# A pairwise-interaction tower: GpSimd's gathers one group ahead, pairs rounded on ScalarE, and layer 0's last chunk in two passes

**Trace summary.** The page is one execution under the profiler, slowest core; times in us unless marked ns, Lnnn a source line. Parts: engine busy times, 40 slices in busy tenths (PEclk is TensorE's granted clock), DMA queues, the critical chain, the costliest instruction groups (busy, mean ns, idle before and its releaser), DMA issues.

```text
span 665.4 us, 11940 instructions
## 1 busy us (share of the span) xinstructions
PE 629.3 (95%) x2825; PEld 497.2 (75%) x2825; DVE 532.4 (80%) x1198; ACT 499.9 (75%) x1601; POOL 497.2 (75%) x463
## 2 busy tenths in 40 slices
PE   0768979999999999999999999999999999999998
PEld 0345758787878878787879878787879788787767
DVE  1772958999895698999896798999895898989950
ACT  3163858888885688888885798888885798888951
POOL 6868898888888898888888888888888869450000
PEclk9996979999999999999999999999999999999999
DMA  7438440321303040312213050402213040000000
GB/s 235 131 86 267 131 116 18 82 53 30 105 10 124 5 129 2 77 56 58 76 11 122 5 129 3 111 21 69 65 27 107 2 129 2 0 1 0 1 0 1
DMA packets 51623, 43.20 MB, mean 65 GB/s; under 512 B 36953, under 2 KB 40588, under 8 KB 51437
## 3 DMA queue, kind: packets, MB, share of 16 engines
q1 hardware_dynamic: 46081, 40.22, 21.3%
q0 software_dynamic: 5120, 1.29, 2.2%
q10 hardware_dynamic: 364, 1.12, 0.5%
HBM read 40.67 MB, written 1.94 MB: 64 GB/s over the span
## 4 chain that ended last, share of the span: by engine, by line
PE 70%; POOL 15%; issue 5%; POOLq 0%; ACT 0%
PE bank L567 17%; PE bank L569 16%; PE bank L568 16%; POOL emb L407 6%; PE g_ps L590 5%; POOL pairs L264 5%; PE g_ps L580 4%; PE x_ps L528 2%; PE x_ps L529 2%; PE x_ps L530 2%; POOL pair_low L447 2%; POOL pair_high L445 2%; PE x_ps L522 1%; PE turn_ps L507 1%; PE bank L627 1%
## 5 line engine op out<-in xcount | busy, mean ns | idle before, releaser
L721 ACT ACTIVATE terms<-bank,x_tokens 128x128 f32<-128x128 f32 x1472 | 459.0, 509 | 114.5 <-PE bank L569 104.8
L567 PE MATMUL bank<-w_high,x_high 128*128 128x512 f32 (+1 forms) x640 | 276.1, 431 | 1.1 <-DVE x_low L858 1.0
L895 DVE SCALAR_TENSOR_TENSOR chain<-bank,x_tokens,chain 128x128 f32<-128x128 f32 x768 | 218.6, 342 | 47.8 <-PE bank L569 46.2
L569 PE MATMUL bank<-w_high,x_low 128*128 128x512 f32 (+1 forms) x640 | 250.3, 391 | 0.0
L568 PE MATMUL bank<-w_low,x_high 128*128 128x512 f32 (+1 forms) x640 | 250.0, 391 | 0.0
L874 DVE TENSOR_REDUCE x<-terms 128x64 f32<-128x1600 f32 x128 | 231.5, 1809 | 0.4
L567 PEld LDWEIGHTS bank<-w_high,x_high 128*128 128x128 f32 x640 | 121.4, 190 | 35.3 <-issue 5.7
L568 PEld LDWEIGHTS bank<-w_low,x_high 128*128 128x128 f32 x640 | 121.6, 190 | 30.3 <-issue 4.1
L569 PEld LDWEIGHTS bank<-w_high,x_low 128*128 128x128 f32 x640 | 121.0, 189 | 25.9
L407 POOL DMA_INDIRECT emb<-in_tables,ids_block x120 | 115.2, 960 | 31.5 <-issue 28.0
L264 POOL TENSOR_TENSOR pairs<-pairs,firsts 117x512 f32<-117x512 f32 x90 | 116.8, 1298 | 5.6 <-DMA fields_twice<-x_scratch 4.4
(11 more groups left out here) (61 smaller groups left out, 344.4 us busy)
## 6 DMA issues: line engine op xcount, KB each, us to landing
pairs<-x_scratch SPq DMA_DIRECT2D x46, 468.0 KB
firsts<-x_scratch SPq DMA_DIRECT2D x16, 234.0 KB
w<-in_w SPq DMA_DIRECT2D x4, 624.0 KB, 6.0
fields_twice<-x_scratch SPq DMA_DIRECT2D x32, 78.0 KB
w<-in_w SPq DMA_DIRECT2D x1, 2496.0 KB, 14.4
pairs<-x_scratch SPq DMA_DIRECT2D x30, 78.0 KB
emb<-in_tables,ids_block POOLq DMA_INDIRECT x120
x_scratch<-emb SPq DMA_DIRECT2D x32, 40.0 KB
```

What stands on the lines that cost most here:

```text
L567: nc.tensor.matmul(ps, high, w1_high[:, ws], start=True, stop=False)
L569: nc.tensor.matmul(ps, low, w1_high[:, ws], start=False, stop=True).then_inc(s_y, 1)
L721: ins = nc.scalar.activation(terms[t % 2][:, :, ACT_FIELDS.index(i)], bank[k % RING][:, S * r:S * (r + 1)], ACT.Copy, scale=x0_tokens[t // ...
L895: ins = nc.vector.scalar_tensor_tensor(sums, block_ps, x0_i, b1_row[:, :] if step == 0 else v, ALU.mult, ALU.add)
```

**Starting point.**

| | us |
|---|---|
| median of 3 runs (lowest to highest) | 666.46 (666.01 to 666.71) |
| profiled execution, its own time | 667.2 |
| span of its profile | 665.4 |
| TensorE busy | 629.3 |
| VectorE busy | 532.4 |
| ScalarE busy | 499.9 |
| GpSimd busy | 497.2 |
| GpSimd: one spread (L424) | 2.35 |
| first product of TensorE that waits for group 1's pairs: wait | 7.05 |

**Reference program.**

```python
e = jnp.stack([tbl_f[ids[:, f]] for f in range(39)], axis=1)      # 512 x 39 x 16
for w, b in ((w0, b0), (w1, b1), (w2, b2)):                       # fk = 39, 128, 128 and s = 128
    out = jnp.einsum('bid,bjd,ijs->bsd', x0, xk, w.reshape(39, fk, 128)) + b[None, :, None]
    outs.append(out); xk = out
z = jnp.sum(jnp.concatenate(outs[1:], axis=1), axis=-1)           # 512 x 256
h = jnp.maximum(jnp.concatenate([z, dense_ctx], axis=1) @ W_top1 + b_top1, 0.0)
y = jnp.maximum(h @ W_top2 + b_top2, 0.0) @ W_top3
```

**Change tried.** GpSimd gathers for one group ahead and not two, and does so at the head of each group's work. ScalarE makes the rounded part of the pairs at fixed places behind its banks (ROUND_AT: tile and half of the bank number), all but chunks 3 and 4 of group 1; GpSimd keeps the products and the remainders, and multiplies the next group's first two chunks ahead of the spread. The seventh chunk gets a third stack of rows: x0 is stacked three times, and its squares lie under the remainder in one buffer. TensorE multiplies the rounded part and the remainder each by one stack of weights (two products where there was one whole product); the stacks are made once by VectorE. The load of w2 waits until group 1 is loaded, and VectorE's work at the start is put in another order.

```diff
+ROUND_AT = ((3, 3), (3, 4), (0, 1), (1, 1), (1, 4), (2, 1), (2, 3))
...
+            for r, shift in enumerate((SHIFTS - 1, 0, SHIFTS - 1)):
                 if mine[1]:
...
+            sp.wait_ge(s_load[PARTS - 1][1], 16 * LOAD_DMAS[PARTS - 1])
...
-                nc.gpsimd.tensor_copy(pair_high[slot][0:k, :], p).then_inc(s_phigh, 1)
...
+            def squares(n, g):
+                slot_free(n, g, FULL_CHUNKS)
+                pool.sem_inc(s_carry_pool, 1)
+                nc.gpsimd.tensor_tensor(pair_low[FULL_CHUNKS % SLOTS][:, :], fields_thrice[g % 2][:, :],
+                                        fields_thrice[g % 2][:, :], ALU.mult).then_inc(s_square, 1)
+            def low(n, g, c):
+                q, k = n * GROUPS + g, rows_of(c)
+                if c == FULL_CHUNKS:
+                    pool.wait_ge(s_square, q)
+                if not (isinstance(n, int) and n * GROUPS + g == 1 and c < OWN):
+                    pool.wait_ge(s_phigh, (q - 1) * CHUNKS + (c + 1))
+                pool.sem_inc(s_carry_pool, 1)
+                nc.gpsimd.tensor_tensor(pair_low[c % SLOTS][0:k, :], pairs[g % 2][0:k, c, :],
+                                        pair_high[c % SLOTS][0:k, :], ALU.subtract).then_inc(s_plow, 1)
...
-            early_gathers(2, range(0, 7))
+            early_gathers(2, range(0, 6))
...
+            low(0, 1, OWN)
+            squares(0, 1)
+            low(0, 1, FULL_CHUNKS)
+            for c in range(2):
+                products(nc.gpsimd, 0, 2, c)
             spread_rows(0, 1)
-            early_gathers(3, range(GATHERS))
...
-                                gather(g + 2, j, ids_block[:, k:k + 1], s_gather[g % 2])
+                                gather(g + 1, j, ids_block[:, k:k + 1], s_gather[(g + 1) % 2])
...
                     for c in range(CHUNKS):
-                        if g == 2 and c == 3 and more:
-                            lists()
-                        products(nc.gpsimd, *group_of(n, g), c)
-                        if c in SPLIT_CHUNKS:
-                            split(*group_of(n, g), c)
-                        gathers({3: range(2), 4: range(2, 5)}.get(c, ()))
+                        gathers({0: range(4), 1: range(4, 8), 2: range(8, GATHERS)}.get(c, ()))
+                        if c + 2 < CHUNKS:
+                            products(nc.gpsimd, *group_of(n, g), c + 2)
+                        if c == FULL_CHUNKS - 1:
+                            squares(*group_of(n, g))
+                        low(*group_of(n, g), c)
+                    if more or g + 1 < GROUPS:
+                        for c in range(2):
+                            products(nc.gpsimd, *group_of(n, g + 1), c)
                     spread_rows(*group_of(n, g))
-                    gathers(range(5, GATHERS))
...
+                elif last:
+                    pe.wait_ge(s_last, 6)
+                    pe.wait_ge(s_phigh, (q - 1) * CHUNKS + (c + 1))
+                    nc.tensor.matmul(x1_ps[:, :], w0_last[0][:, :], pair_high[c % SLOTS][:, :], start=False, stop=False)
+                    pe.wait_ge(s_plow, (q - 1) * CHUNKS + (c + 1))
+                    mm = nc.tensor.matmul(x1_ps[:, :], w0_last[1][:, :], pair_low[c % SLOTS][:, :],
+                                          start=False, stop=True)
...
+            def round_pairs(n, g, c):
+                q = n * GROUPS + g
+                act.wait_ge(s_prod, q * CHUNKS + (c + 1))
+                if c >= SLOTS:
+                    act.wait_ge(s_chunk, q * CHUNKS + (c - SLOTS + 1))
+                else:
+                    last = max(x for x in range(CHUNKS) if x % SLOTS == c)
+                    act.wait_ge(s_chunk, (q - 1) * CHUNKS + (last + 1))
+                nc.scalar.copy(pair_high[c % SLOTS][:, :], pairs[g % 2][:, c, :]).then_inc(s_phigh, 1)
...
+                    for c, at in enumerate(ROUND_AT):
+                        later = c < 2
+                        if at == (tile, q) and not starting and (ahead_by(2) if later else ahead):
+                            round_pairs(*group_of(n, g + 1 + later), c)
```

More of the change, by code:

```diff
@@ L70 @@
 PARTS = PART_OF_CHUNK[-1] + 1
-LOAD_DMAS = [1 + 2 * (part == 0) + 2 * (part == PARTS - 1) for part in range(PARTS)]
-SPLIT_CHUNKS = (0, 1, 2, 3, 4, 5)
+LOAD_DMAS = [1 + 2 * (part == 0) + 3 * (part == PARTS - 1) for part in range(PARTS)]
+SPLIT_CHUNKS = tuple(range(CHUNKS))
 SLOTS = 3
+ROUND_AT = ((3, 3), (3, 4), (0, 1), (1, 1), (1, 4), (2, 1), (2, 3))
+OWN = 5
 WHOLE = 3
@@ L126, in dlrm_tower @@
         w0_pair = sb("w0_pair", [CHUNK_ROWS, CHUNKS, S])
-        w0_high = sb("w0_high", [CHUNK_ROWS, len(SPLIT_CHUNKS), S], F32R)
-        w0_low = sb("w0_low", [CHUNK_ROWS, len(SPLIT_CHUNKS), S], F32R)
+        w0_high = sb("w0_high", [CHUNK_ROWS, FULL_CHUNKS, S], F32R)
+        w0_low = sb("w0_low", [CHUNK_ROWS, FULL_CHUNKS, S], F32R)
+        w0_last = [sb(f"w0_last{r}", [CHUNK_ROWS, S], F32R) for r in range(2)]
         w1_high = sb("w1_high", [P, FIELDS * S], F32R)
@@ L150, in dlrm_tower @@
         firsts = [sb(f"firsts{n}", [CHUNK_ROWS, GROUP]) for n in range(2)]
-        fields_twice = [sb(f"fields_twice{n}", [LAST_ROWS, GROUP]) for n in range(2)]
+        fields_thrice = [sb(f"fields_thrice{n}", [CHUNK_ROWS, GROUP]) for n in range(2)]
         pair_high = [sb(f"pair_high{n}", [CHUNK_ROWS, GROUP], F32R) for n in range(SLOTS)]
@@ L160, in dlrm_tower @@
             .rearrange("p (c s) -> p c s", s=S)
+        swap_last, whole_last = (terms[1][0:CHUNK_ROWS, :, :].rearrange("p s t -> p (s t)")
+                                 [:, (CHUNKS + x) * S:(CHUNKS + x + 1) * S] for x in range(2))
+        high_last = pair_high[0][:, 0:S]
         w_top1c, ctx_t = (terms[0][0:CTX_ROWS, :, :].rearrange("p s t -> p (s t)")[:, 512 * h:512 * (h + 1)]
@@ L213, in dlrm_tower @@
         s_prod = sem("products_ready")
+        s_last = sem("last_chunks_weights_steps")
+        s_square = sem("squares_ready")
+        s_own = sem("pair_high_of_pool_ready")
         s_w0h = sem("w0_high_ready")
@@ L238, in dlrm_tower @@
         s_ysb = sem("y_ready")
-        EARLY, LATE = 13, 5
+        EARLY, LATE = 18, 5
         block = ctx.enter_context(nc.Block())
@@ L260, in products @@
                             + 16 * LOAD_DMAS[part] * (g // 2 + 1))
[L261 to L264, removed]
+            p = pairs[g % 2][:, c, :]
+            other = firsts[g % 2] if c < FULL_CHUNKS else fields_thrice[g % 2]
+            eng.tensor_tensor(p, p, other[:, :], ALU.mult).then_inc(s_prod, 1)
         def load_group(eng, g, mine=(True, True)):
@@ L281, in load_group @@
                 if part == 0 and mine[0]:
-                    eng.dma_start(fields_twice[g % 2][0:FIELDS, :], x0[0:FIELDS, :]).then_inc(s_load[0][g % 2], 16)
+                    eng.dma_start(fields_thrice[g % 2][0:FIELDS, :], x0[0:FIELDS, :]).then_inc(s_load[0][g % 2], 16)
             if mine[0]:
-                eng.dma_start(fields_twice[g % 2][FIELDS:LAST_ROWS, :], x0[0:FIELDS, :])\
+                eng.dma_start(fields_thrice[g % 2][FIELDS:CHUNK_ROWS, :],
+                              bass.AP(x0.tensor, 0, [[0, 2], [GROUP, FIELDS], [1, GROUP]]))\
                     .then_inc(s_load[PARTS - 1][g % 2], 16)
-            for r, shift in enumerate((SHIFTS - 1, 0)):
+            for r, shift in enumerate((SHIFTS - 1, 0, SHIFTS - 1)):
                 if mine[1]:
@@ L316, in _ @@
                 sp.dma_start(w0_swap[:, 2 * r:2 * r + 2, :], by_field(a["w0_swap"], r)).then_inc(s_early, 16)
-            sp.dma_start(w0_pair[0:LAST_ROWS, FULL_CHUNKS, :], a["w0_pair_last"]).then_inc(s_early, 16)
-            sp.dma_start(w0_swap[0:FIELDS, FULL_CHUNKS, :], a["w0_swap_last"]).then_inc(s_early, 16)
+            for r, (pair, swap) in enumerate(((w0_pair[:, FULL_CHUNKS, :], w0_swap[:, FULL_CHUNKS, :]),
+                                              (whole_last, swap_last))):
+                sp.dma_start(pair[0:LAST_ROWS, :], a["w0_pair_last"]).then_inc(s_early, 16)
+                sp.dma_start(pair[LAST_ROWS:CHUNK_ROWS, :], a["w0_pair_last"][FIELDS * r:FIELDS * (r + 1), :])\
+                    .then_inc(s_early, 16)
+                sp.wait_ge(s_zero, r + 1)
+                sp.dma_start(swap[0:FIELDS, :], a["w0_swap_last"]).then_inc(s_early, 16)
+                if r == 0:
+                    sp.dma_start(swap[LAST_ROWS:CHUNK_ROWS, :], a["w0_swap_last"]).then_inc(s_early, 16)
             sp.dma_start(b0[:, :], a["b0"]).then_inc(s_early, 16)
@@ L322, in _ @@
             sp.dma_start(b1_row[:, :], a["b1"].to_broadcast([P, S])).then_inc(s_early, 16)
-            sp.wait_ge(s_zero, 2)
+            sp.wait_ge(s_zero, 4)
             for r in range(3):
@@ L400, in take_ids @@
                 nc.gpsimd.tensor_copy(ids_block[:, 0:groups * GATHERS],
-                                      ids_all[:, bass.ds((n * GROUPS + 4) * GATHERS, groups * GATHERS)])\
+                                      ids_all[:, bass.ds((n * GROUPS + 3) * GATHERS, groups * GATHERS)])\
```

(116 more changed lines are left out.)

**Outcome.** The edit cost 6.8% of the run time.

The changed kernel took 711.58 us (median of 4 runs, 706.63 to 712.47), against 666.24 us before: a ratio of 1.068 (95% interval 1.065 to 1.071). It is slower by 45 us, and the profiled spans differ by nearly as much, 709.7 us against 665.4 us.

The account below looks back on a forecast made before the run. The prediction took TensorE to bound the steady part. From 666.5 us it took 5.8 us for the seventh chunk and 5 us at the start, and added 24 us of waits: 679.7, taken as 679 us, range 661 to 690.

Parts of the forecast that it names:

- TensorE bounds the steady part: Steady part: TensorE is busy throughout a 37 us stretch, so a change counts only by shortening its stream or making it wait.
- The seventh chunk in two passes: Seventh chunk on TensorE: two rounded products of 0.23 us replace one of 0.86 us, saving 0.39 us in 15 groups, 5.8 us.
- The wait at chunk 0: Ordinary groups: TensorE waits 2.0 us for the first remainder, about 0.4 us more at chunk 2; ten groups, 24 us.
- One group of four is spared: Layer 2 and later places for layer 0 hide TensorE's wait in one group of four; ten groups pay it.
- the sum: Whole kernel: 666.5 - 5.8 - 5 + 24 = 679.7 us, taken as 679 us.
- ScalarE's load goes into its slack: Steady part: rounding adds about 3.7 us to ScalarE per group, which its slack takes.
- The gain of 5 us at the start: Start: the 3.6 us wait for group 2's first remainder and the half clock behind it mostly go, 5 us less.
- The strongest way to the other side: Long groups: GpSimd, rid of seven roundings, gets ahead, TensorE never waits, only two gains remain: 656 us; faster 0.23.

**Why the prediction was right in its direction and 33 us short.**

The main cause of the 45 us is a loop between ScalarE and GpSimd that ends in a wait of TensorE: ScalarE rounds chunk 6 late, behind bank 7 of the third tile; only then can GpSimd make the last remainder, then two products, the spread, four gathers, a product and the next group's first remainder, 13.7 us in all, for which TensorE waits 1.6 to 2.7 us in 12 groups. Behind some of these waits it goes on at the lower clock. With only the roundings of chunks 5 and 6 moved forward the kernel took 679.8 us and not 711.6 us; with only the gathers moved behind the remainders, 683.0 us.

Point by point:

- TensorE bounds the steady part, and a change counts by its stream and its waits: right.
- The seventh chunk in two passes saves 0.39 us per group: right, 0.86 us became 0.46 us.
- The wait at chunk 0: the mechanism was right, link by link, and its size nearly. Forecast were 2.0 us, plus 0.4 us at chunk 2, in ten groups, 24 us. Measured in an ordinary group were 1.9 us at chunk 0 (1.6 us of it listed as a wait of the product) and 0.3 us at chunk 2. The listed waits behind the first are 12, of 1.6 to 2.7 us, 22.2 us in all.
- One group of four is spared: wrong. The other places for layer 0 hold for chunks 0 to 2 only at the start, since the loop's body works the next block's first two tiles as its own fifth group, with the ordinary places. And layer 2 hides nothing, as its products (212.5 to 225.4 us in the first such group) come ahead of the third tile, where chunk 6 is rounded (240.5 us). These are the groups with the longest waits, 2.5 to 2.7 us, for GpSimd also copies its list of indices there, 0.8 us that the sum left out.
- The step that failed is the sum, which priced a wait of TensorE at its own length, put the lower clock behind it at nothing and left it to the range. The mean granted clock fell from 0.987 to 0.966. A span loses (1 - mean clock) of itself to the lower level: 0.034 x 709.7 = 24.1 us against 0.013 x 665.4 = 8.7 us, so 15 us more. This is an estimate and somewhat high, since TensorE stands idle in part of these stretches. The Trainium skill ("TensorE: Matmul & The Clock Gate", Part 1) names the same two levels and an idle TensorE as what brings the lower; the trace agrees, since each slow stretch in the body of the run stands behind a wait, five of them behind one of only 1.6 us (product spacing 0.43 us from 204.7 to 208.2 us).
- ScalarE's load goes into its slack: nearly right. With the roundings earlier and its loop written out the kernel took 670.7 us with all roundings still on ScalarE, and TensorE lost some 0.13 us per group behind ScalarE's terms, which it doesn't lose in the kernel before. What was missed is its jump back, once per block: its pause there grew from 1.7 to 4.5 us, TensorE stalled 2.8 us behind it and went on at the lower clock. Writing out ScalarE's loop alone took away 10.5 us (701.1 us), and 9.1 us when done beside the earlier roundings.
- The gain of 5 us at the start: wrong. The first wait for a remainder grew from 3.6 to 8.3 us. The ten gathers that left this place had covered the load of group 2: its products, at 85.3 us before, now stand at 75.4 us behind a wait of 4.6 us for the load, then come the spread and four gathers, and the first remainder is as late as it was (87.3 us against 87.5 us). In turn the wait of 7.05 us for group 1's pairs is gone, as they were ready at 46 us and not 51.5 us. That second effect was not forecast either; the two about cancel (the turn of group 2 stands at 90.36 us before and at 90.20 us after).
- The strongest way to the other side (GpSimd gets ahead, no wait) did not come: GpSimd had the time, idle for 91.9 us, but at the wrong place, ahead of the last remainders and not ahead of the gathers.

Taken together, as an estimate: 679.7 us forecast, plus 15 for the clock, 5.5 for TensorE's two stalls behind the jumps (the clock behind them is in the 15), 5 for the start, and about 4 by which the waits and short delays exceed the 24 us, is 709 us; 711.6 us were measured. With the roundings earlier and ScalarE's loop written out, 4.3 us stay over the kernel before; there the short delays at chunks 0 and 2 and behind ScalarE's terms still cost 0.7 us in an ordinary group, more than the 0.39 us that the seventh chunk saves.

Not settled: why ScalarE's pause at the jump grew. The pauses of 4.5 to 6.2 us, ScalarE's or VectorE's, came where the next group's load was running or had just ended: the DMA engines were 67% busy from 222 to 228 us, ahead of ScalarE's pause in the changed kernel, but only 7% during it, and 83% and then 46% during VectorE's. In the kernel before, the DMA engines stood at 1 to 6% there and the pause was 1.7 us; with ScalarE's loop written out and the gathers two groups ahead they stood at 0 to 5%, and VectorE showed no such pause. No run moved the load alone.

**What to carry to other kernels.**

Work that moves to an idle engine takes along that engine's place in time: count not only its load, but at which moment of the period it delivers, and follow what must come behind it until the bound engine needs it; here two constants were worth 32 us. In an order that two engines pass through in turn, cures don't add: moving the gathers back gave 28.6 us and moving the roundings forward 31.8 us, and with ScalarE's loop written out besides, both moves took 678.0 us where the roundings' move without the gathers' took 670.7 us. And a wait of TensorE is priced with the lower clock behind it.

**What the runs showed of the hardware.**

- A wait of 1.6 us was enough, in some groups and not in others, for TensorE to come back at 1.2 GHz for about 3.5 us (5 of 9 such waits; in the kernel before, waits of 3.6 and 7.1 us had it, and its waits of 1.0 and 1.1 us had not). With it a group took 38.2 us, without it 36.9 us. The length of the wait doesn't decide it alone: with the gathers moved back, the roundings forward and ScalarE's loop written out a wait of 1.54 us had it and one of 2.33 us had not, and with only the gathers moved waits of 2.47 and 2.51 us had not.
- A jump back in an engine's program can cost that engine several microseconds, shown by the profile as idle time before an instruction released by "issue" (1.6 to 1.7 us in the kernel before, 4.4 to 4.5 us in the changed one). ScalarE's pause in the changed kernel and in the kernel before:

```profile
233.87 0.42 ACT L799 COPY g_block<-g_ps 128x320 f32<-128x320 f32 x1 [4.49 <-issue]
```

```profile
223.79 0.43 ACT L735 COPY g_block<-g_ps 128x320 f32<-128x320 f32 x1 [1.67 <-issue]
```

The third time the end of the body is passed there is no jump, and no pause: the group with layer 2 took 47.74 us there against 52.87 and 52.53 us. The Trainium skill ("Runtime: NRT & Kernel Launch", section "Instruction fetch mechanics") says that a taken branch breaks the sequential prefetch and that, where its target isn't in the part of the program already held, the engine stalls until the target is fetched by DMA. The run with ScalarE's loop written out, where ScalarE's pause is gone, agrees as to the branch; that the fetch waits behind other DMA traffic no run here shows by itself.
